# Batch norm factors moved ahead of the checks of the gathered tiles in an edge sort

### What does this kernel compute?

```python
def _bn(h, gamma, beta, mean, var):
    return (h - mean) * (gamma * jax.lax.rsqrt(var + BN_EPS)) + beta
...
# layer 0, three times:
agg = jax.ops.segment_sum(h[src], dst, num_segments=N)
h = h + agg
h = jnp.maximum(_bn(h @ W1[i] + b1[i], g[i, 0], be[i, 0], rm[i, 0], rv[i, 0]), 0.0)
h = h @ W2[i] + b2[i]
h = jnp.maximum(_bn(h, g[i, 1], be[i, 1], rm[i, 1], rv[i, 1]), 0.0)
...
h = jnp.maximum(_layernorm(x, axis=-1), 0.0)
x = x + _L0_gnn_ref(h, edge_index, ...)
```

### What was edited?

The call of `factor_work` moves from behind the layer norm factors to a place between the statistics and the checks of the tiles. A wait for the square roots that it reads (two, made on ScalarE) is added ahead of it.

```diff
             for b in range(NB):
                 e.bn_aggr(mv[:, b, :], stats[:, b, :]).then_inc(ch.sem, ch.up())
             spread_at.append(ch.n)
+            e.wait_ge(s["rooted"], len(roots))
+            factor_work(ch)
             for c in range(BG):
                 e.wait_ge(s[f"tile{c}"], 16)
                 e.tensor_scalar(junk[:, c, :], tiles[:, c, :], start_col[:, c:c + 1].bitcast(F32), 0.0, ALU.is_lt, ALU.add,
...
             e.wait_ge(s["rooted"], 3)
             net.rsqrt(ch, inv, mv[:, :, 1], root[:, :], off)
             e.scalar_tensor_tensor(off, mv[:, :, 0], -1.0, inv, ALU.mult, ALU.mult).then_inc(ch.sem, ch.up())
-            factor_work(ch)
 
             for g in range(0, BG, 4):
```

### What did one profiled run look like?

How to read it: one execution, slowest core, us unless ns; L and a number is a source line. 1 busy time by engine, 2 the same in 40 slices (tenths; PEclk the granted TensorE clock), 3 DMA queues, 4 the chain that set the end, 5 groups by cost and what they waited for, 6 DMA issues and landing times.

```text
span 4103.5 us, 59929 instructions
## 1 busy us (share of the span) xinstructions
PE 3755.9 (92%) x17331; PEld 2936.9 (72%) x17331; DVE 3058.7 (75%) x5526; ACT 2492.7 (61%) x4754; POOL 1351.6 (33%) x1941
## 2 busy tenths in 40 slices
PE   0118889999999999999899999999999999999999
PEld 0116678888888644555688888888888888888887
DVE  9989956576587777877668667766866876786685
ACT  1119956656656787777565655565565565566655
POOL 0021135533545310000361343244244234346624
PEclk9999999999999999999999999999999999999999
DMA  2019964544543322221143344344344434433444
GB/s 63 0 53 363 366 200 124 141 129 124 144 130 105 94 70 77 71 63 54 58 113 108 107 128 119 107 126 126 108 121 123 110 104 129 121 100 110 117 133 135
DMA packets 234208, 489.81 MB, mean 119 GB/s; under 512 B 32579, under 2 KB 100924, under 8 KB 233495
## 3 DMA queue, kind: packets, MB, share of 16 engines
q1 hardware_dynamic: 213084, 432.93, 36.8%
q0 software_dynamic: 7856, 46.93, 3.2%
q10 hardware_dynamic: 12938, 6.05, 0.7%
HBM read 396.99 MB, written 43.87 MB: 107 GB/s over the span
## 4 chain that ended last, share of the span: by engine, by line
PE 50%; issue 0%; ACT 0%; DVE 0%; POOL 0%; ACTq 0%; POOLq 0%
PE ps L2187 40%; PE ps L2305 3%; PE ps L2306 3%; PE ps L2308 1%; PE ps L2307 1%; PE ps L2349 1%; PE ps L2335 0%; PE ps L2219 0%; PE ps L2291 0%; PE ps L2330 0%; PE ps L2225 0%; PE ps L2210 0%; ACT wide L2035 0%; PE ps L2202 0%; PE ps L2154 0%
## 5 line engine op out<-in xcount | busy, mean ns | idle before, releaser
L2187 PE MATMUL ps<-wide,hi 128*128 128x512 f32 (+2 forms) x5537 | 2135.8, 388 | 20.2 <-issue 9.5
L2187 PE MATMUL ps<-wide,lo 128*128 128x512 f32 (+2 forms) x5537 | 2075.3, 379 | 0.0
L2035 DVE CAST wide<-ring 128x1536 fp32r<-128x1536 uint8 (+2 forms) x1274 | 1311.1, 1029 | 552.2 <-PE ps L2187 546.7
L2187 PEld LDWEIGHTS ps<-wide,hi 128*128 128x128 f32 x5537 | 1041.0, 188 | 222.2 <-issue 30.2
L2187 PEld LDWEIGHTS ps<-wide,lo 128*128 128x128 f32 x5537 | 1042.7, 188 | 185.7
L2035 ACT CAST wide<-ring 128x768 fp32r<-128x768 uint8 (+1 forms) x1274 | 1152.9, 905 | 3.8 <-DMA ring<-count 3.0
L2401 ACT CAST hi<-high 128x128 fp32r<-128x128 f32 x1274 | 381.3, 299 | 983.1 <-PE ps L2187 604.2
L2126 POOL TENSOR_TENSOR lo<-hN,high 128x128 fp32r<-128x128 f32 x686 | 565.1, 827 | 762.7 <-PE ps L2187 467.8
L2126 POOL TENSOR_TENSOR lo<-hB,high 128x128 fp32r<-128x128 f32 x588 | 499.7, 850 | 763.9 <-PE ps L2187 546.3
L2183 PE MATMUL ps<-hN,hB 128*128 128x512 f32 (+1 forms) x1274 | 525.1, 569 | 5.6 <-DVE aggT L2364 4.2
L2394 ACT ACTIVATE hN<-aggT,source_scores 128x512 f32<-128x512 f32 (+1 forms) x637 | 428.7, 695 | 118.1 <-PE ps L2183 86.7
(11 more groups left out here) (246 smaller groups left out, 3468.9 us busy)
## 6 DMA issues: line engine op xcount, KB each, us to landing
ring<-count SPq DMA_DIRECT2D x490, 320.0 KB, 2.9
ring<-count SPq DMA_DIRECT2D x441, 256.0 KB, 2.6
ring<-count SPq DMA_DIRECT2D x490, 224.0 KB, 2.5
wide<-aggT POOLq DMA_DIRECT2D x49, 896.0 KB, 6.2
count<-aggT SPq DMA_DIRECT2D x49, 800.0 KB, 4.0
xN<-in_x ACTq DMA_DIRECT2D x1, 2744.0 KB
out<-xN SPq DMA_DIRECT2D x1, 1064.0 KB
out<-xN SPq DMA_DIRECT2D x1, 896.0 KB
```

Source lines behind the costliest of these rows:

```text
L2035: return copy(wide[:, g % WIDE_SLOTS, c0:c1].rearrange("p (t u f) -> p t u f", u=2, f=P), rows[:, g % row_slots, c0:c1].rearrange("p (t f ...
L2187: ins = e.matmul(ps[:, c, 0:size], part[:, g % CUT_SLOTS, :], wide[:, g % WIDE_SLOTS, w0:w0 + size], start=k == 0 and part is hi, stop=k = ...
```

### What were the times without the change?

| what | value |
|---|---|
| median of 3 runs | 4113.06 us (4111.96 to 4113.61) |
| the profiled execution's own time | 4105.15 us |
| its span in the trace | 4103.5 us |
| TensorE matmul busy | 3755.9 us (92%) |
| VectorE busy | 3058.7 us (75%) |
| ScalarE busy | 2492.7 us (61%) |
| GpSimd busy | 1351.6 us (33%) |
| idle time of TensorE before the matmuls of line 2187, the costliest group | 20.2 us |

### What did the forecast say?

GpSimd's back-to-back gathers were taken to bound the sort stage; of 5.92 us moved, 1.58 come off its end and the rest becomes VectorE idle time, so 4113.06 - 1.6 = 4111.5 us, range 4108 to 4114.5.

### What happened to the run time?

New time over old: 0.9983, so close to no change.

The changed kernel takes 4105.18 us, the kernel before 4111.57 us beside it (medians of 19 runs each): a ratio of 0.9983, 95% interval 0.9977 to 0.9989. One of the 19 runs of the changed kernel took 6849.45 us, at a mean granted clock of 0.679 where the others had 0.994 or more; the ratio leaves it out.

The account below looks back on a forecast made before the run.

Parts of the forecast that it names:

- 5.92 us in one piece: Sort stage, VectorE after the last check: the moved batch norm factors run from 272.07 to 277.99 us.
- The term of 1.58 us: End of sort stage: second key group starts at 280.36 us instead of 281.94, so 1.58 of 5.92 us come off.
- The forecast that the gathers keep their times: Sort stage: GpSimd's ten tile gathers and ten slot gathers, issued back to back, stay unchanged in time.
- the factors fit into the waits for tiles: Sort stage: moved factors run from 257.65 to near 263.6 us, while tiles that landed meanwhile wait.
- the first slot gather wasn't late: Sort stage: the first start address is there at 264.3 us, well before the first slot gather at 268.03.
- VectorE had caught up at the last tile: Sort stage: with checks of about 0.7 us including followers, VectorE has caught up by the last tile at 269.90 us.
- The rival of the prediction: Long matmul stretch: TensorE's 20.2 us idle time might grow by half, to 4122 us; slower by over 0.2%: 0.04.

Follow-up runs that it names:

- the second trace of the same kernel: The kernel before, unchanged, timed against itself with a new profile: 4111.98 us, ratio 1.000; its profiled execution took 4111.86 us.
- the dependent chain: The changed kernel plus 19 scratch-tile maxima on VectorE at the factors' old place, each waiting for the one before: 4115.59 us, ratio 1.0006.
- the independent ones: The changed kernel plus 19 operations at the factors' old place, into separate scratch tiles with no wait between them: 4112.20 us, ratio 0.9999.

### Why was the prediction wrong?

The forecast was a gain of 1.6 us, by a sum over the sort stage alone; the change gave 6.4 us. The direction and the order of the work were right, the size wasn't.

- **Main cause: at the old place the factors took 12.0 us, not 5.9.** In an ordinary execution of the kernel before, VectorE's operations there, behind the checks and beside GpSimd's slot gathers, are held up, with most starts 0.7 or 1.4 us apart until 284.30 us. Ahead of the checks, beside the tile gathers, the same operations take 5.88 us and lie in time that VectorE waited anyway. The count stage, which follows, starts at 289.37 us in place of 296.56, 7.19 us sooner; some 6.1 us of that (12.04 - 5.92) are the hold-up. The spans of these two traces are 6.6 us apart, the medians of the timed runs 6.4.
- **The place was shown to matter, by putting other work there and the factors elsewhere.** Nineteen unrelated operations put at the old place in the changed kernel brought it to 4115.59 us and were held up in the same way. The factors put behind the key groups, where no gather runs, took 5.83 us although all of them lay on the path (4110.05 us).
- **The step that failed: that the factors take "5.92 us in one piece" behind the checks, of which 1.58 us come off.** The 5.92 us were read from a trace whose own execution took 4105.15 us, 7.9 us under the median of the timed runs, and was set against that median. That execution was without the hold-up; with the hold-up the same factors take 12.04 us. All 19 timed runs of the kernel before, at 4109.8 us or more, were above that execution's time. The table of times showed the gap of 7.9 us before the prediction, and nothing was made of it.
- **The term of 1.58 us came out as 1.15, against the trace without the hold-up.** It was how much sooner VectorE starts the second group of keys. ScalarE's copy of that group ended at 281.19 us, where it had ended at 280.36 in a stretch that began 0.42 us earlier, so 0.41 us late. The last of the group's four slot gathers took 1.19 us beside VectorE's first key group, where it had taken 0.95; the rest is not traced. The forecast that the gathers keep their times missed by this much.
- **What held:** the factors fit into the waits for tiles, the first slot gather wasn't late, and VectorE had caught up at the last tile.
- **The rival of the prediction, more idle time of TensorE in the long matmul stretch, did not come:** 19.1 us before its costliest group against 20.2. But later stages do differ by more than the shift that reaches them: with 0.7 us of work added at the end of the sort stage, the changed kernel took 2.4 us more. In one trace of each, 4.6 us apart, TensorE waited 1.6 us longer for a transfer at the end of the count stage, and its first 16 matmuls after a later change of stage took 10.07 us in place of 8.66, with a mean granted clock of 0.83 against 0.91 there; whether the shift made these is not shown.
- **Left open: what holds VectorE up.** Three causes were tried and fell. It isn't a late semaphore between dependent operations (independent ones were held up too, 4112.20 us), nor a port by which VectorE reads SBUF (operations that read only PSUM were held up by 9.5 us), nor the drain in which GpSimd's queue ends (with another wait ahead of it the factors took 12.08 us). Nor is it shown why one execution of the kernel before went without it. The recording may have a part in it: in the 4 us from 274 us the trace without the hold-up holds 75 semaphore events, the second trace of the same kernel 8. But the changed kernel's trace holds 8 too, and the record has a span for every timed run, so none is known to be free of recording.

### What carries over to other kernels?

Before a sum is built on a trace, compare the profiled execution's own time with the timed runs; where it lies outside them, the trace may lack the very thing that the change acts on, so take another profile of the same kernel first. Work whose result is not needed soon belongs into waits for data ahead of a critical hand-over, not beside the last gathers behind it: here small operations took 12.0 us there and put off the next stage, and 14 us earlier they took 5.9 us of time in which VectorE waited anyway. And a lower mean clock in a stretch costs time only where it falls on work: compare where the same instructions start and end.

### What did the hardware show that was not expected?

- Beside GpSimd's slot gathers VectorE started small operations mostly 0.7 or 1.4 us apart, whether they read SBUF or PSUM and whether or not they depended on each other, after some had run at full pace (five of the dependent chain, eleven of the independent ones). With the dependent chain the last gap ended at 283.65 us, though TensorE had begun to transpose the last list of slots at 282.27 us. The Trainium skill, in "SBUF — State Buffer", section "Who interferes with whom", has VectorE and GpSimd in each other's way only over their shared ports, and an operation with at most one input from SBUF, outside the two-port modes, not at all. By that rule the run with inputs from PSUM alone would have been free of GpSimd; it had 9.5 us of idle time, so either the rule does not hold here or the hold-up does not come from the ports.
- The eight operations of the first key group, which came after 3.50 us of idle time of VectorE, were not held up in the changed kernel, though slot gathers still ran beside them; there two gathers became longer (1.19 and 1.46 us). The eight of the second group, after 1.23 us of idle time, were not held up either. The Trainium skill, in "TensorE: Matmul & The Clock Gate", section "Architectural detail: the array is 16× 32×32, not 1× 128×128", gives VectorE a queue of eight instructions. Eight operations that are already in the queue would fit this, but no run here shows it.
